# A mixed two-layer network: in the expert stages POOL makes all the query-key products of batches 2 and 3, and the last expert's chunks are interleaved

## The chip, the cores and the metric

The kernel runs on one core of one Trainium2 chip. The metric is the device time of one launch in microseconds. The kernel before took 2796.73 us, the median of 3 runs (2793.65 to 2797.88).

## What is computed

The reference runs eight blocks over an input of 4096 tokens of 128 numbers, each with a residual sum: a selective scan, a small feed-forward block, causal multi-query attention, the feed-forward block again, causal single-head attention, an expert layer, full attention with 16 heads, and the same expert layer again. Both expert layers are the part that the change touches. Cut to what matters, one of them is:

```python
def _L1_ffn_ref(hidden_states, ...):          # hidden_states: S=4 rows (the batches), B=1024, H=128
    ln1 = _ln(hidden_states, ln1_weight, ln1_bias)
    qkv = (ln1 @ qkv_weight.T).reshape(S, B, N_KV, (Q_PER_KV + 2) * HEAD_DIM)
    q, k, v = ...                              # 16 heads of 8; 8 heads of keys and values
    scores = jnp.einsum('sbhd,tbhd->bhst', q, k) / jnp.sqrt(jnp.float32(HEAD_DIM))
    attn = jax.nn.softmax(jnp.where(causal[None, None], scores, NEG), axis=-1)
    attn_out = jnp.einsum('bhst,tbhd->sbhd', attn, v).reshape(S, B, H)
    hidden_after_attn = hidden_states + attn_out @ proj_weight.T
    x = _ln(hidden_after_attn, ln2_weight, ln2_bias).reshape(-1, H)
    probs = jax.nn.softmax(x @ router_weight, axis=-1)
    top_p, top_i = jax.lax.top_k(probs, TOP_K)         # 8 experts, 2 choices, normed
    ...                                                # a slot for each choice, capacity 1280
    act = jax.nn.gelu(jnp.einsum('ech,ehf->ecf', exp_in, moe_w1), approximate=False)
    exp_out = jnp.einsum('ecf,efh->ech', act, moe_w2)
    ...                                                # weighted and added back to its token
    return hidden_after_attn + moe.reshape(S, B, H)
```

The attention here goes across the four batches, not along a sequence: batch r attends to batches 0 to r, for each of the 1024 places and each head alone. So batch 0 has one score per head and place, batch 3 has four.

## The kernel before

The program is written by hand, engine by engine: each stage opens a block with one stream of instructions for each of SyncE, POOL (GpSimd), ScalarE, VectorE and TensorE, and semaphores tie them together. Nothing reorders them later. Stages are separated by a barrier of all engines. The expert layer is the function `experts`, run as `moe5` after five stages and as `moe7` at the very end, with the full attention between them.

**Its first half** treats one batch (8 tiles of 128 tokens) after another; in the code a batch is a "row" r. TensorE turns the normed tiles (`turn` of kind A), ScalarE takes them, TensorE multiplies them by the qkv weights, and VectorE or ScalarE take the result into `QKV` (`take_q`, 16 pieces, four for each batch). Then for each batch r:

- `products(r)`: r + 1 element-wise products of 128x1024 numbers, the queries of batch r by the keys of batch t (helper `product`, L1576). `POOL_PRODUCTS` says which t POOL makes; VectorE makes the others. Before, POOL makes t = 0 of batches 2 and 3.
- `scores(r)` on VectorE: a wait on `multiplied` for POOL's products, one long reduction (L1871) over all products of the batch, the maximum, the subtraction.
- `exps(r)` on ScalarE (L1764), then `weights(r)` on VectorE: sum, reciprocal, and the weighted values (helper `weighted`, L1580). Of batch 1, `POOL_VALUES` gives t = 0 to POOL.
- TensorE turns and adds up the weighted values (`turn` of kind C, L2072, which waits on both `valued_dve` and, for batch 1, `valued_pool`), ScalarE takes them, TensorE projects them (L2102), `attended(r)` on VectorE adds them to the residual and makes the moments, `scale_row(r)` turns these into scale and shift.
- The normed tiles go through TensorE again (kind R, L2108) for the router's logits. `choose(r)` on VectorE finds two experts for each token in some twenty small instructions and signals `chosen`. TensorE's `counts(r)` (L2119 to L2126) counts the tokens ahead of each. `slots(r)` on VectorE (L1952 to L1961) makes the slot numbers and signals `slotted`.
- `send(r)` on POOL (L1703) scatters the batch's tiles to the experts' lists in memory: 16 indirect DMAs, each generated by POOL.

Three orders matter below. On POOL the stream is `products(2)`, `values(1)`, `send(0)`, `products(3)`, `send(1)`, `send(2)`, `send(3)`. On TensorE `attended_then(r)` puts `counts(r - 1)` behind the turns C of batch r:

```python
turn(("C", r, 0))
turn(("C", r, 1))
counts(r - 1)
use(("C", r, 0))
use(("C", r, 1))
```

And on VectorE, `slots(r)` waits for `counts(r)` before it signals `slotted`.

**The second half** starts when all 64 scatters have landed. For each of 8 experts TensorE turns the gathered rows, makes the hidden layer (`hidden`, L2184, 12 groups in three chunks of 4, 4 and 2 tiles), and the outputs (`outputs`, L2196, in the same chunks). ScalarE applies the gelu, VectorE scales the outputs into `y` (L2027), and POOL scatters them (L1721, one indirect DMA for a tile, ten for an expert). After the last scatter SyncE reads everything back and VectorE adds it up.

## Time and profile before

| What | Value |
|---|---|
| median of the runs | 2796.73 us (2793.65 to 2797.88) |
| the profiled execution, its own time | 2793.16 us |
| its span, first to last instruction | 2791.4 us |
| mean granted clock of TensorE | 0.918 |
| busy: TensorE matmul, VectorE, ScalarE, POOL | 2320.7, 1989.0, 1532.9, 876.0 us |
| first expert stage, from VectorE's first norm | from about 1357 to 1704 us |
| second expert stage | from 2444.7 us to the end |
| POOL's products L1576: 4 in all, on `moe_even` and `moe_odd` | 4.9 and 4.8 us |

The page of the profile gives shares of the whole span, and these say little here: the two expert stages are some 700 of 2791 us. What a change in them is worth is read from the timelines of the stage, engine by engine, and from the chain of work that ended last. In the timelines a line is the start, the duration, the engine, the line of the code, the operation, what it writes and reads with the shapes, how many such instructions are merged, and in brackets how long the engine stood idle before and what ended that. A duration holds the time that an instruction stood blocked at its start.

### The profile page before, as it was taken

The page shows a single profiled execution, that of the slowest core. Times are in us where ns is not written, and L with a number is a line of the kernel's source. Part 1 is how long each engine was busy: PE and PEld are TensorE (multiplying, and loading weights), DVE is VectorE, ACT ScalarE, POOL GpSimd, SP SyncE. Part 2 cuts the span into 40 slices and gives each one's busy share as a digit, 9 for nine tenths or more (in the row PEclk, how much of TensorE's full clock was granted, in tenths as well). Part 3 has the DMA queues.
Part 4 walks back from the last instruction along what each step waited for, and adds up shares of the span by engine and source line. Part 5 has one row for each costly group of instructions (what it writes and reads, how often), then busy time and mean ns, then how long its engine had stood idle before and what let it go on. Part 6 is the DMA issues. An engine that isn't in the chain of part 4 may idle for free. (4 is left out here: it accounts for less than half of the span.)

```text
span 2791.4 us, 41723 instructions
## 1 busy us (share of the span) xinstructions
PE 2320.7 (83%) x15744; PEld 1134.9 (41%) x15744; DVE 1989.0 (71%) x3793; ACT 1532.9 (55%) x2071; POOL 876.0 (31%) x942
## 2 busy tenths in 40 slices
PE   6887579999999999778754992999999999964695
PEld 2232334344344444356553770222223222254474
DVE  7999857578677777655683226999999999577232
ACT  6776365656556555343431321588888888752231
POOL 4666311011011011020154542571533601135444
PEclk8999789999999999989866995899999999976898
DMA  3000000000000000000202312303122131021323
GB/s 110 0 0 1 20 1 1 1 1 1 1 1 1 1 1 1 3 4 1 79 32 60 106 59 81 65 13 65 25 43 43 30 60 16 9 91 36 88 91 126
DMA packets 167336, 95.32 MB, mean 34 GB/s; under 512 B 111457, under 2 KB 151649, under 8 KB 167137
## 3 DMA queue, kind: packets, MB, share of 16 engines
q1 hardware_dynamic: 157920, 73.50, 10.8%
q0 software_dynamic: 9216, 19.15, 2.0%
q8 instruction: 126, 2.06, 0.3%
q14 instruction: 74, 0.60, 0.1%
HBM read 32.42 MB, written 35.03 MB: 24 GB/s over the span
## 5 line engine op out<-in xcount | busy, mean ns | idle before, releaser
L2653 DVE TENSOR_REDUCE full_mxh<-full_p 128x1 f32<-128x512 f32 x1024 | 623.1, 681 | 32.7 <-PE full_p L2744 32.4
L2588 ACT ACTIVATE full_PT<-full_p 128x1024 f32<-128x1024 f32 x512 | 524.1, 1024 | 131.7 <-PE full_p L2756 119.5
L2744 PE MATMUL full_p<-full_KT,full_QT 48*128 48x512 bf16 x1024 | 349.7, 395 | 20.4 <-issue 15.6
L1035 DVE TENSOR_TENSOR mqa_sums<-mqa_sums,mqa_pT 128x1024 f32<-128x1024 f32 x224 | 309.1, 1420 | 59.7 <-ACT mqa_pT L945 47.1
L2773 PE MATMUL full_pO<-full_PT,full_V 128*9 128x256 f32 x4096 | 317.5, 382 | 10.6 <-ACT full_OT L2570 7.7
L945 ACT ACTIVATE mqa_pT<-mqa_pS 128x1024 f32<-128x1024 f32 x224 | 220.9, 1024 | 178.8 <-PE mqa_pS L1200 134.8
L2756 PE MATMUL full_p<-full_QM,full_KT 64*128 64x512 bf16 x1024 | 310.1, 383 | 0.8 <-DVE full_mxh L2653 0.8
L1200 PE MATMUL mqa_pS<-mqa_qT,mqa_kT 128*128 128x512 f16 x1152 | 278.5, 380 | 0.0
L853 POOL TENSOR_TENSOR mqa_q<-mqa_qn,mqa_q 128x1024 f16<-128x1024 f32 x32 | 76.3, 2385 | 637.4 <-DVE mqa_q L1011 637.4
L1821 ACT ACTIVATE moe_QKV<-moe_ps 128x512 f32<-128x512 f32 (+1 forms) x192 | 99.1, 526 | 257.6 <-PE moe_ps L2184 256.1
L1218 PE MATMUL mqa_pO<-mqa_pT,mqa_kv 128*64 128x512 f32 x896 | 217.6, 607 | 0.0
L1721 POOL DMA_INDIRECT parts<-moe_y,moe_place x160 | 153.2, 957 | 186.1 <-DVE moe_y L2027 142.2
L393 POOL TENSOR_TENSOR scan_dBu<-scan_Bs,scan_du 128x1024 f32<-128x1024 f32 x64 | 150.8, 2358 | 93.7 <-DVE scan_state L491 69.6
L1200 PEld LDWEIGHTS mqa_pS<-mqa_qT,mqa_kT 128*128 128x128 f16 x1152 | 103.0, 98 | 186.6 <-issue 64.3
L1703 POOL DMA_INDIRECT rows_in<-moe_X,moe_slot_in x128 | 130.9, 1022 | 93.6 <-DVE moe_slot_in L1961 56.4
L491 DVE TENSOR_TENSOR_SCAN scan_state<-scan_dA,scan_dBu 128x1024 f32<-128x1024 f32 x64 | 146.4, 2288 | 17.4 <-ACT scan_dA L587 14.8
L2001 DVE TENSOR_SCALAR moe_QKV<-moe_ps,moe_ln2w,moe_ln2b 128x512 f32<-128x512 f32 (+1 forms) x48 | 32.1, 717 | 160.6 <-PE moe_ps L2172 160.5
L2196 PE MATMUL moe_ps<-moe_W,moe_QKV 128*128 128x128 f32 x1280 | 145.6, 275 | 0.0
L2196 PEld LDWEIGHTS moe_ps<-moe_W,moe_QKV 128*128 128x128 f32 x1280 | 144.3, 192 | 0.1
L2756 PEld LDWEIGHTS full_p<-full_QM,full_KT 64*128 64x128 bf16 x1024 | 56.9, 94 | 210.4 <-issue 186.6
L2184 PE MATMUL moe_ps<-moe_QKV,moe_W 128*128 128x512 f32 (+1 forms) x384 | 142.2, 527 | 0.0
L2744 PEld LDWEIGHTS full_p<-full_KT,full_QT 48*128 48x128 bf16 x1024 | 90.3, 93 | 108.9 <-DVE full_mxh L2653 84.0
(440 smaller groups left out, 3873.0 us busy)
## 6 DMA issues: line engine op xcount, KB each, us to landing
moe_rows<-rows_in SPq DMA_DIRECT2D x32, 264.0 KB, 4.7
moe_W<-in_moe_w SPq DMA_DIRECT2D x32, 256.0 KB, 3.1
parts<-zeros SPq DMA_DIRECT2D x32, 256.0 KB, 4.3
rows_in<-zeros SPq DMA_DIRECT2D x20, 264.0 KB, 5.1
moe_HA<-parts SPq DMA_DIRECT2D x8, 512.0 KB, 6.6
moe_odd<-parts SPq DMA_DIRECT2D x8, 512.0 KB, 7.3
parts<-moe_y,moe_place POOLq DMA_INDIRECT x160, 2.2
moe_rows<-rows_in SPq DMA_DIRECT2D x16, 132.0 KB, 4.7
```

The source lines that it names most:

```text
L393: pool.tensor_tensor(dBu[:, n % 2, :], Bs[:, n % 2, :], du[:, b % 2, :], ALU.mult)\
L945: act.activation(exps(g, half).rearrange("p a c -> p (a c)"), pS[:, half].rearrange("p a c -> p (a c)"), ACT.Exp, scale=16.0 / UNIT ** 2). ...
L1035: dve.tensor_tensor(total, total, exps(g, half), ALU.add).then_inc(s["summed"], 1)
L1200: ins = pe.matmul(pS[:, half, c, :], kT[:, b % 2, v, bass.ts(kt, P)], qT[:, qt, HB * half + 4 * c:HB * half + 4 * c + 4, :].rearrange("p h ...
L1218: ins = pe.matmul(pO[64 * par:64 * par + 64, half, :], kv[:, b % 2, kt, DH:2 * DH], exps(g, half)[:, par, :], start=(kt == 0), stop=(kt == ...
L1721: pool.indirect_dma_start(out=ex.parts, out_offset=bass.IndirectOffsetOnAxis(ap=place[:, u, t:t + 1], axis=0), in_=y[:, u, t, :], in_offse ...
L2196: ins = pe.matmul(ps[:, 6 + m % 2, bass.ts(j, D)], hT[:, f, bass.ts(t0 + j, P)], W2[:, u, f, :], start=(f == 0), stop=(f == FC - 1))
L2588: act.activation(PT[:, j % 4, :], p2[:, 2 * (j % 2):2 * (j % 2) + 2, :].rearrange("p a c -> p (a c)"), ACT.Exp).then_inc(s["exped"], 1)
L2653: dve.tensor_reduce(mxh[:, u % 2, j // 2, 1 - j % 2, half:half + 1], bank_of(key), AX.X, ALU.max)\
L2744: pe.matmul(bank_of(key), QT[rows, b % 2, pr, bass.ts(qt, P)], KT[rows, b % 2, pr, bass.ts(half, 512)], start=True, stop=True).then_inc(s[ ...
L2756: ins = pe.matmul(p2[:, 2 * par + half, :], KT[rows, b % 2, pr, bass.ts(kt, P)], QM[rows, u % 2, bass.ts(half, 512)], start=True, stop=True)
L2773: ins = pe.matmul(pO[32 * c:32 * c + DH + 1, bass.ts(part, 256)], V1[:, b % 2, kt, 2 * pr + par, :], PT[:, (2 * kt + par) % 4, 512 * half ...
```

## The change

Five edits, all inside `experts`, so each acts twice in a launch:

- `POOL_PRODUCTS` gives POOL all three products of batch 2 and all four of batch 3. POOL's stream keeps its order. VectorE's calls of `products(2)` and `products(3)` go.
- On VectorE `slots(0)` thereby follows `choose(0)`, and `slots(1)` follows `choose(1)`.
- On ScalarE `exps(2)` moves behind `norm(3)`, the takes of batch 3 and its `take_q`.
- On VectorE the memset of `t` ahead of the first moments goes (`t` is written by the next instruction anyway).
- On TensorE the last expert's chunks are interleaved: the hidden layer of chunks 0 and 1, the outputs of chunk 0, the hidden layer of chunk 2, the outputs of chunks 1 and 2.

```diff
-    POOL_PRODUCTS = {1: (), 2: (0,), 3: (0,)}
+    POOL_PRODUCTS = {1: (), 2: (0, 1, 2), 3: (0, 1, 2, 3)}
...
                 hidden(1)
                 take(*C(1))
-                exps(2)
                 norm(3)
                 take(*A(3))
                 take_q(12, 13, 14, 15)
+                exps(2)
                 routed(1)
...
                 mean, var, t = (core.tmp[:, k, :] for k in range(3))
-                step(dve.memset(t, 0.0))
                 moments(dve, step, core.stats, D, mean, var, t, 0.0)
...
                 choose(0)
-                products(2)
                 slots(0)
                 scores(2)
...
                 choose(1)
-                products(3)
                 slots(1)
                 scores(3)
...
-                for e in range(NE):
+                for e in range(NE - 1):
                     hidden(e)
-                    if e + 1 < NE:
-                        rows_turned(e + 1)
+                    rows_turned(e + 1)
                     outputs(e)
+
+                last = NE - 1
+                hidden(last, (0, 1))
+                outputs(last, (0,))
+                hidden(last, (2,))
+                outputs(last, (1, 2))
```

POOL's stream in the expert stage, between the copy of the first values and the scatters. L1576 is a product of queries and keys, L1580 the weighted values of batch 1, L1703 a `send`:

```order
 L1683 COPY moe_first<-moe_QKV 128x1024
-L1576 TENSOR_TENSOR moe_even<-moe_QKV 128x1024
+L1576 TENSOR_TENSOR moe_even<-moe_QKV 128x1024 x3
 L1580 TENSOR_TENSOR moe_odd<-moe_E,moe_QKV 128x1024
 L1703 DMA rows_in<-moe_X,moe_slot_in 18432x132 x16
-L1576 TENSOR_TENSOR moe_odd<-moe_QKV 128x1024
+L1576 TENSOR_TENSOR moe_odd<-moe_QKV 128x1024 x4
 L1703 DMA rows_in<-moe_X,moe_slot_in 18432x132 x48
```

The weighted values of batch 1 now stand behind three products in place of one, and the last 48 scatters behind four in place of one.

VectorE's stream around the end of `choose(0)` before (L1944 is its last instruction, L1952 to L1961 are `slots(0)`, L1871 begins `scores(2)`):

```order
L1944 SCALAR_TENSOR_TENSOR moe_X<-moe_second,moe_X 128x8
L1576 TENSOR_TENSOR moe_even<-moe_QKV 128x1024 x2
L1952 TENSOR_SCALAR moe_room<-moe_ps 128x64
L1953 TENSOR_TENSOR moe_base<-moe_ps,moe_ebase 128x64
L1955 TENSOR_TENSOR moe_kept<-moe_hot,moe_room 128x128
```

and the same place in the changed kernel, whose lines stand one higher:

```order
L1943 SCALAR_TENSOR_TENSOR moe_X<-moe_second,moe_X 128x8
L1951 TENSOR_SCALAR moe_room<-moe_ps 128x64
L1952 TENSOR_TENSOR moe_base<-moe_ps,moe_ebase 128x64
L1954 TENSOR_TENSOR moe_kept<-moe_hot,moe_room 128x128
L1955 TENSOR_REDUCE moe_keep<-moe_kept 128x16
```

The two products between the choice and the slots are gone; around `choose(1)` it is three.

TensorE's end of the stage in the changed kernel (L2182 is the hidden layer, L2195 the outputs; before, the last twelve matmuls of the hidden layer stood ahead of all 40 of the outputs):

```order
L2182 MATMUL moe_ps<-moe_QKV,moe_W 128x512 x8
L2195 MATMUL moe_ps<-moe_W,moe_QKV 128x128 x16
L2182 MATMUL moe_ps<-moe_QKV,moe_W 128x256 x4
L2195 MATMUL moe_ps<-moe_W,moe_QKV 128x128 x24
L1600 UNCONDITIONAL_BRANCH
```

The outputs of chunk 0 come ahead of the hidden layer's chunk 2.

## Rows read from the trace of the kernel before

**Rows 1.** The chain that ended last, second expert stage: start us, us, engine, what
```profile
2526.70 4.43 DVE moe_E L1871
...
2547.67 9.22 PE moe_ps L2072 x64
...
2559.77 0.96 POOL rows_in L1703
...
2756.49 1.14 DVE moe_y L2027 x4
```

**Rows 2.** POOL's timeline: start us, us, line, operation, [idle <-releaser]
```profile
2480.46 2.50 POOL L1576 TENSOR_TENSOR moe_even<-moe_QKV 128x1024 f32<-128x1024 f32 x1 [18.17 <-ACT moe_QKV L1759]
2482.92 2.94 POOL L1580 TENSOR_TENSOR moe_odd<-moe_E,moe_QKV 128x1024 f32<-128x1024 f32 x1
2495.29 1.07 POOL L1703 DMA_INDIRECT rows_in<-moe_X,moe_slot_in  x1 [9.44 <-DVE moe_slot_in L1961]
...
2516.02 0.96 POOL L1703 DMA_INDIRECT rows_in<-moe_X,moe_slot_in  x1 [0.30 <-issue]
2517.01 2.38 POOL L1576 TENSOR_TENSOR moe_odd<-moe_QKV 128x1024 f32<-128x1024 f32 x1
```

**Rows 3.** VectorE's timeline, the same stretch
```profile
2444.73 0.09 DVE L1827 MEMSET tmp<- 128x32 f32 x1 [0.98 <-PEq L101]
...
2480.75 3.29 DVE L1580 TENSOR_TENSOR moe_odd<-moe_E,moe_QKV 128x1024 f32<-128x1024 f32 x1
...
2492.22 0.23 DVE L1952 TENSOR_SCALAR moe_room<-moe_ps 128x64 f32<-128x64 f32 x1
...
2516.67 2.81 DVE L1928 TENSOR_TENSOR moe_hot<-moe_e,moe_idx 128x64 f32<-128x64 f32 x1
...
2520.87 3.50 DVE L1576 TENSOR_TENSOR moe_odd<-moe_QKV 128x1024 f32<-128x1024 f32 x3
```

**Rows 4.** TensorE's timeline, the same stretch
```profile
2486.00 5.75 PE L2072 MATMUL moe_ps<-ident,moe_odd 128*128 128x128 f32 x32 [0.48 <-POOL moe_odd L1580]
2491.59 0.19 PE L2119 MATMUL moe_ps<-moe_sel,moe_before 128*128 128x64 bf16 x1
```

**Rows 5.** Windows of 0.8 us: TensorE's granted clock is the third column from the right
```profile
2490.00:2490.80 0.80, 0.80 (x8) 0.80 (x8) 0.80 (x1) 0.39 (x1) 0.00 (x0) 0.95 0.00 0
2551.00:2551.80 0.80, 0.80 (x6) 0.80 (x6) 0.53 (x4) 0.29 (x1) 0.00 (x0) 0.67 0.00 0
2608.80:2609.60 0.80, 0.80 (x2) 0.34 (x1) 0.56 (x5) 0.22 (x1) 0.00 (x0) 0.53 0.00 0
```

**Rows 6.** POOL's and VectorE's timelines in the multi-query attention
```profile
691.28 2.79 POOL L858 TENSOR_TENSOR mqa_nrm<-mqa_nrm,mqa_g2row 128x1024 f32<-128x1024 f32 x1 [5.55 <-ACT mqa_nrm L895]
694.15 3.22 POOL L863 TENSOR_TENSOR X<-X,mqa_nrm 128x1024 f32<-128x1024 f32 x1
...
693.64 4.82 DVE L1035 TENSOR_TENSOR mqa_sums<-mqa_sums,mqa_pT 128x1024 f32<-128x1024 f32 x2 [1.77 <-ACT mqa_pT L945]
```

**Rows 7.** POOL's and VectorE's timelines, two sends beside VectorE's values
```profile
2511.23 1.96 POOL L1703 DMA_INDIRECT rows_in<-moe_X,moe_slot_in  x1 [0.30 <-issue]
...
2508.87 3.50 DVE L1580 TENSOR_TENSOR moe_even<-moe_E,moe_QKV 128x1024 f32<-128x1024 f32 x3
```

**Rows 8.** ScalarE's timeline, the fourth row's norm and the last of its takes
```profile
2499.64 3.17 ACT L1586 ACTIVATE moe_nrm<-X,moe_sh,moe_rr 128x128 f32<-128x128 f32 x8
...
2509.22 0.60 ACT L1759 ACTIVATE moe_QKV<-moe_ps 128x512 f32<-128x512 f32 x1 [0.36 <-PE moe_ps L2092]
```

**Rows 9.** VectorE's timeline, first expert stage: the first row's slots
```profile
1403.31 0.23 DVE L1952 TENSOR_SCALAR moe_room<-moe_ps 128x64 f32<-128x64 f32 x1 [0.20 <-PE moe_ps L2126]
```

**Rows 10.** The last expert: TensorE's, VectorE's and POOL's timelines
```profile
2744.12 8.76 PE L2184 MATMUL moe_ps<-moe_QKV,moe_W 128*128 128x512 f32 x24
...
2760.06 1.13 DVE L2027 TENSOR_SCALAR moe_y<-moe_ps,moe_gate 128x128 f32<-128x128 f32 x4 [2.45 <-PE moe_ps L2196]
...
2762.94 0.96 POOL L1721 DMA_INDIRECT parts<-moe_y,moe_place  x1 [0.30 <-issue]
```

More of the change, by code:

```diff
@@ L2173, in rows_turned, with hidden @@
                         ins.then_inc(s["turned"], 1)
-                def hidden(e):
+                def hidden(e, chunks=(0, 1, 2)):
                     u = e % 2
                     pe.wait_ge(weights_loaded[u], 32 * (e // 2) + 32)
-                    for c, (t0, n) in enumerate(CH):
+                    for c in chunks:
+                        t0, n = CH[c]
                         pe.wait_ge(s["x_copied"], 3 * e + c + 1)
@@ L2185, in hidden, with outputs @@
                                       start=True, stop=True).then_inc(s["h_made"], 1)
-                def outputs(e):
+                def outputs(e, chunks=(0, 1, 2)):
                     u = e % 2
-                    for c, (t0, n) in enumerate(CH):
+                    for c in chunks:
+                        t0, n = CH[c]
                         m = 3 * e + c
```

## The prediction

> **What bounds the kernel now.** I read the chain that ended last first, for the second expert stage. The reader is to see four things in it [rows 1]: the long reduction of `scores(3)` at 2526.70, the turns of the weighted values of batch 3 at 2547.67, the first scatter of `send(2)` at 2559.77, and the last expert's first scaled outputs at 2756.49. Whatever moves `scores(3)` moves everything behind it. Then I read POOL's and VectorE's timelines side by side, since the change shifts work between these two. POOL looks free: it stands idle 18.17 us before its first product and 9.44 us before `send(0)` [rows 2]. But it has its two orders in the stream: the values of batch 1 stand behind the products of batch 2, and the products of batch 3 behind the 16 scatters of `send(0)`, which take from 2495.29 to 2517.01.
>
> **POOL and VectorE block each other.** The product on POOL takes 2.38 us [rows 2], the same product on VectorE 3.50 / 3 = 1.17 us [rows 3]. While POOL's product ran from 2517.01 to 2519.39, a tiny VectorE instruction with two inputs in SBUF took 2.81 us, to 2519.48, where one of 64 columns takes 0.23 [rows 2, 3]. The values at 2480.75 took 3.29 us beside the product at 2480.46, to 2484.04 [rows 2, 3]. Where both have work in line, they take turns: two POOL operations in a row, 2.79 and 3.22 us, beside two VectorE sums that took 4.82 us together [rows 6]. The first sum waited for POOL's first operation (694.07), POOL's second for that sum (695.2) and then ran 2.2 us to 697.37, the second sum waited for it and ended at 698.46. The Trainium skill, "SBUF — State Buffer", section "Who interferes with whom", has the same: a VectorE instruction with two SBUF inputs and a GpSimd instruction that reads SBUF exclude each other. By that rule, the trace agrees (2.81 us for some 0.2).
>
> **Term 1, the slots of batch 0 come later.** Second stage, the clock of the rows. POOL's first product ends at 2482.96, VectorE's values at 2484.04 as before. The second product waits for these and ends 2.2 us later, 2486.2; one small instruction of `choose(0)` (0.2) slips in, the third product ends at 2488.6; another slips in, and the values of batch 1 follow. These ran to 2485.86 before [rows 2], 1.82 us after VectorE let go at 2484.04. Now they end at 2490.6: 4.7 us later. `choose(0)` suffers meanwhile: two of its instructions wait for POOL, some 3.6 us, but it still ends at 2493.4.
>
> TensorE's turns of batch 1 waited for exactly POOL's values (2486.00, idle 0.48, released by POOL) and `counts(0)` stands behind them, at 2491.59 [rows 4]. So the counts come 4.7 us later. And TensorE now idles 5.2 us instead of 0.48 ahead of the turns. Its granted clock was 0.50 (1.2 GHz) from the start of the turns until about 2490.05 [rows 5], 4.05 of the 5.6 us. The turns of batch 3 began at 2547.67 at 0.50 and had full clock (2.4 GHz) from about 2551.5, 3.9 us on; the expert loop, behind 27 us of idling, got it about 4.8 us on, near 2609.55 [rows 1, 5]. The bounds: 3.9 us on, which is no loss, and never, where the 1.55 us at full clock take twice that, +1.5. I take 4.8 us: 0.75 more at half speed costs +0.4.
>
> Before, VectorE reached `slots(0)` at 2492.22 [rows 3], 0.2 us behind the counts, since it was making products; in the first stage the counts came last, by the same 0.20 us [rows 9]. Taking the two products away there is therefore worth 0.2 us and not 2.4. Slots(0): +4.7 + 0.4 - 0.2 = **+4.9 us**.
>
> **Term 2, from there to `scores(3)`.** Before, 2526.70 - 2495.29 = 31.4 us from the first scatter. VectorE's own chain filled this time, with its three products (3.5) and the 2.6 us for which POOL's product blocked it. Both go. But POOL's chain is as long: 21.7 us of scatters [rows 2], then four products of 2.38 (9.5; what slips in between is paid for by the 0.2 that a product behind a wait saves), then the last two instructions of `slots(1)`, which wait for the fourth product, about 0.4. That is 31.6: **+0.2 us**. VectorE's saved six microseconds turn into a wait for `multiplied`. The turns of batch 2 don't come last: the values end 4.9 us later, 2517.3 (2512.37 before [rows 7]), 48 turns are done by some 2525, and `slots(1)` then crawls between POOL's products to 2531.8. Bounds of the term: four products at 2.2 each, the net time behind a wait [rows 6], give 0.7 less, -0.5; four that each lose another 0.3 to VectorE give +1.4.
>
> ScalarE's edit costs nothing and gives nothing. The norm of batch 3 waited behind `exps(2)` until 2499.64 and the last take ended at 2509.82 [rows 8]. Now the block can start once the projected turns are taken, near 2497, and ends near 2507; `exps(2)` behind it is still ahead of its use, as the values of batch 2 began at 2508.87 [rows 7] and now begin 4.9 us later. POOL doesn't want batch 3 before 2521.9. That early readiness is the cover; without it, a late `exps(2)` would cost what it is late.
>
> From `scores(3)` on, the same instructions follow in the same order, on VectorE, then TensorE, then 32 scatters; they move as one block.
>
> **Term 3, the end.** The last expert's first outputs no longer wait for the hidden layer's chunk 2. The layer takes 8.6 us from 2744.12 to the outputs' start at 2752.72 (its row of 8.76 overlaps them) [rows 10], for 8 groups of 512 columns and 4 of 256, or 20 units of 256; chunk 2 is 4 of them, 1.7 us. POOL could start 1.7 us earlier. Its fifth scatter (2762.94 [rows 10]) would come at 2761.2, but needs the second chunk of `y`, ready as before at 2760.06 + 1.13 = 2761.19, plus the 0.27 that POOL takes to wake: 2761.46. **-1.5 us.** Bounds 0 and -1.7. The memset: 0.09 us and its step [rows 3], **-0.1 us**.
>
> **Sum.** Second stage +4.9 + 0.2 - 1.5 - 0.1 = +3.5 us. In the first stage POOL's products meet VectorE a little otherwise and the values come 4.4 later; +3.4 by the same steps. Together **+6.9 us**. Against the profiled execution: 2793.16 + 6.9 = 2800.1. The median of the runs lies 3.6 above that execution, so the forecast is 2796.7 + 6.9 = **2803.6 us**. What a measurement of this kernel can tell from no change is about 0.2%, 5.6 us; the forecast lies just beyond it.
>
> **Rivals.**
>
> *A: slower by less, within 0.2%.* POOL's four products of batch 3 take 2.2 each in a row, as behind a wait [rows 6], and not 2.38: -0.7 a stage, +5.5 in all, 2802.2. Against it: the lone product of this very shape took 2.38 [rows 2]. A second way to the same place: beside VectorE's values a scatter took 1.96 in place of 0.96 [rows 2, 7], and `send(0)` 21.7 us in place of 20.2; if the two don't meet again, it is 1.5 us shorter a stage, 2800.6, and with the first 2799.2. The Trainium skill, "SBUF — State Buffer", section "Who interferes with whom", infers that a two-input operation doesn't hold up the writing of descriptors; by it `send(0)` would take those 20.2 us. By that rule, the trace disagrees: 1.96 us, so I keep 21.7. Chance of either, 0.27.
>
> *B: faster.* POOL is no bound, and VectorE's relief counts. The place is the wait for `multiplied` ahead of `scores(3)`, the price six products of p us on POOL: a stage costs 3.5 - 6 x (2.38 - p). It is zero at p = 1.8, and faster by over 0.2% needs p under 1.33, about VectorE's own pace of 1.17. At p = 1.2 it would be -3.6 a stage, 2789.6. For it: POOL's 18 us of idling. Against it: no POOL operation of this size in the rows takes under 2.1 net. Chance 0.08.
>
> *C: slower by more.* TensorE keeps half clock through the turns of batch 1 (+1.1 over my value), products lose time to VectorE's small instructions (+1.2), and the interleaving brings nothing (+1.5): up to +3.8 a stage, 2811. A typical mix of these gives 2808. Chance 0.13.
>
> *D: the change doesn't do what it says.* The streams show each move, so this gets no chance of its own.
>
> **How the numbers follow.** The forecast has 0.52. Of it, a tenth or so lies under 5.6 us. Slower by over 0.2%: 0.47 + 0.13 = 0.60; within 0.2%: 0.27 + 0.05 = 0.32; faster: 0.08. The range reaches from 2798.0 (A with both its ways, and a little for the measurement) to 2810.0 (C but for its extreme).
>
> **What would show it.** Right: POOL's three products of batch 2 in a row, its values of batch 1 ending 4 to 5 us later, TensorE's turns of batch 1 waiting for them; a VectorE wait ahead of `slots(0)` of some 3.5 us; L1871 of batch 3 starting right behind POOL's fourth product; the stage from the first norm to the last scatter of `send(3)` longer by 5, and the end shorter by 1.5. Wrong: `scores(3)` released by VectorE's own work, products under 2 us, or small VectorE instructions that run through beside POOL's products.

## The result, and the profile after

| | before | after |
|---|---|---|
| median of five runs | 2795.95 us (2793.65 to 2797.88) | 2806.28 us (2804.43 to 2810.73) |
| ratio, 95% interval | | 1.0038 [1.0025, 1.0051] |
| span of the profiled execution | 2791.4 us | 2803.5 us |
| its own time | 2793.16 us | 2805.29 us |
| mean granted clock of TensorE | 0.918 | 0.916 |

The kernel became slower by 10.3 us in the medians; 6.9 were predicted. The median of before is here one of five runs; the forecast of 2803.6 us started from 2796.73, the median of three, and lies 2.7 us under the measured one. To compare the stages I count from VectorE's first norm in each (1361.85 and 2449.55 us before, 1361.87 and 2456.92 after). `slots(0)` stands for the start of its first instruction, `scores(3)` for the start of its long reduction:

| us after the stage's first norm | before, 1st / 2nd stage | after, 1st / 2nd stage | difference |
|---|---|---|---|
| POOL's first product starts | 29.61 / 30.91 | 29.73 / 30.05 | +0.1 / -0.9 |
| POOL's values of batch 1 end | 35.36 / 36.31 | 39.86 / 40.18 | +4.5 / +3.9 |
| `slots(0)` | 41.46 / 42.67 | 45.56 / 46.03 | +4.1 / +3.4 |
| `scores(3)` | 76.06 / 77.15 | 82.20 / 82.59 | +6.1 / +5.4 |
| last scatter of `send(3)` ends | 149.92 / 151.03 | 156.51 / 156.98 | +6.6 / +6.0 |
| last scatter of the last expert ends | 319.54 / 320.66 | 324.87 / 325.38 | +5.3 / +4.7 |

The chain of work that ended last, second stage of the kernel after (start us, us, engine, what):

```profile
2486.97 8.22 POOL moe_even L1576 x3
2495.18 1.93 POOL moe_odd L1580
2497.24 5.41 PE moe_ps L2069 x32
2505.26 3.36 DVE moe_E L1870
...
2527.25 9.93 DVE moe_X L1943
2539.51 4.43 DVE moe_E L1870
...
2560.47 9.76 PE moe_ps L2069 x64
2573.10 0.96 POOL rows_in L1703
```

Two rows are new beside those of before [rows 1]. POOL's three products and its values of batch 1 now stand on the chain, as predicted. And then a single instruction, L1943 of `choose(1)`, for 9.93 us: it was not predicted. POOL's timeline of the same stretch:

```profile
2486.97 8.22 POOL L1576 TENSOR_TENSOR moe_even<-moe_QKV 128x1024 f32<-128x1024 f32 x3 [17.44 <-ACT moe_QKV L1759]
2495.15 1.95 POOL L1580 TENSOR_TENSOR moe_odd<-moe_E,moe_QKV 128x1024 f32<-128x1024 f32 x1
2506.03 1.07 POOL L1703 DMA_INDIRECT rows_in<-moe_X,moe_slot_in  x1 [8.93 <-DVE moe_slot_in L1960]
...
2527.76 9.37 POOL L1576 TENSOR_TENSOR moe_odd<-moe_QKV 128x1024 f32<-128x1024 f32 x4
2539.75 1.00 POOL L1703 DMA_INDIRECT rows_in<-moe_X,moe_slot_in  x1 [2.62 <-DVE moe_slot_in L1960]
```

VectorE's, beside it:

```profile
2487.67 1.97 DVE L1879 TENSOR_TENSOR moe_E<-moe_E,moe_den 128x256 f32<-128x256 f32 x1
2489.67 3.28 DVE L1580 TENSOR_TENSOR moe_odd<-moe_E,moe_QKV 128x1024 f32<-128x1024 f32 x1
2493.38 1.89 DVE L1918 SCALAR_TENSOR_TENSOR moe_cand<-moe_dist,moe_e 128x64 f32<-128x64 f32 x1
2495.56 1.62 DVE L1920 TENSOR_TENSOR moe_hot<-moe_e,moe_idx 128x64 f32<-128x64 f32 x1
...
2499.90 0.18 DVE L1943 SCALAR_TENSOR_TENSOR moe_X<-moe_second,moe_X 128x8 f32<-128x8 f32 x1
2502.95 0.23 DVE L1951 TENSOR_SCALAR moe_room<-moe_ps 128x64 f32<-128x64 f32 x1 [2.87 <-PE moe_ps L2123]
...
2527.25 9.92 DVE L1943 SCALAR_TENSOR_TENSOR moe_X<-moe_second,moe_X 128x8 f32<-128x8 f32 x1
2537.20 0.23 DVE L1951 TENSOR_SCALAR moe_room<-moe_ps 128x64 f32<-128x64 f32 x1
2539.51 4.42 DVE L1870 TENSOR_REDUCE moe_E<-moe_odd 128x512 f32<-128x4096 f32 x1
```

The two timelines are read against each other. In the first half the engines take turns: L1918 and L1920 get in between two POOL operations, each late by some 1.5 us. In the second half they don't. The 8-column L1943 took 0.18 us in `choose(0)`; in `choose(1)` it started at 2527.25, half a microsecond ahead of POOL's recorded products, and ended at 2537.17, with the last of the four (2527.76 + 9.37 = 2537.13). In the first stage the same instruction took 10.04 us. Only behind it could `slots(1)` run, 2537.20 to 2539.5, and `scores(3)` behind that.

TensorE's turns of batch 1 and the counts, beside [rows 4]:

```profile
2497.24 5.41 PE L2069 MATMUL moe_ps<-ident,moe_odd 128*128 128x128 f32 x32 [5.68 <-POOL moe_odd L1580]
2502.49 0.19 PE L2116 MATMUL moe_ps<-moe_sel,moe_before 128*128 128x64 bf16 x1
```

and windows of 0.8 us behind the start of these turns (the granted clock is the third column from the right, as in [rows 5]):

```profile
2499.00:2499.80 0.80, 0.80 (x6) 0.80 (x5) 0.71 (x5) 0.00 (x0) 0.00 (x0) 0.50 0.00 0
2500.00:2500.80 0.80, 0.80 (x6) 0.80 (x6) 0.08 (x1) 0.00 (x0) 0.00 (x0) 0.63 0.00 0
2501.00:2501.80 0.80, 0.80 (x9) 0.80 (x9) 0.00 (x0) 0.50 (x1) 0.00 (x0) 1.00 0.00 0
```

TensorE waited 5.68 us for POOL's values, where it had waited 0.48. The clock rose from 0.50 (1.2 GHz) to 1.00 (2.4 GHz) about 3.35 us after the turns began (0.63 x 0.8 us in the middle window puts it at 2500.59), sooner than the 4.05 us of before, and the turns took 5.41 us and not 5.75.

The end of the last expert: TensorE's outputs, VectorE's scaled outputs of the chunks, POOL's scatters:

```profile
2769.85 5.52 PE L2195 MATMUL moe_ps<-moe_W,moe_QKV 128*128 128x128 f32 x48
...
2768.32 1.13 DVE L2024 TENSOR_SCALAR moe_y<-moe_ps,moe_gate 128x128 f32<-128x128 f32 x4 [9.83 <-PE moe_ps L2195]
2773.62 1.12 DVE L2024 TENSOR_SCALAR moe_y<-moe_ps,moe_gate 128x128 f32<-128x128 f32 x4 [4.17 <-PE moe_ps L2195]
...
2769.73 0.96 POOL L1721 DMA_INDIRECT parts<-moe_y,moe_place  x1 [3.48 <-DVE moe_y L2024]
...
2775.03 0.96 POOL L1721 DMA_INDIRECT parts<-moe_y,moe_place  x1 [0.55 <-DVE moe_y L2024]
```

The fifth scatter waits for the second chunk, as predicted: 2773.62 + 1.12 = 2774.74, and 0.29 until POOL starts.

### The profile page after: what moved, and what is told of

Same layout as the page of the kernel before. It is cut to its first block and busy times, and to the rows that moved or that the text cites. A ratio compares the mean times of both kernels' runs of the same rounds, so it can differ in the third digit from the quotient of the medians.

```text
span 2803.5 us, 41674 instructions
## 1 busy us (share of the span) xinstructions
PE 2321.8 (83%) x15703; PEld 1137.4 (41%) x15744; DVE 1999.9 (71%) x3781; ACT 1534.1 (55%) x2071; POOL 900.1 (32%) x952
## 5 line engine op out<-in xcount | busy, mean ns | idle before, releaser
L2657 DVE TENSOR_REDUCE full_mxh<-full_p 128x1 f32<-128x512 f32 x1024 | 622.7, 678 | 33.1 <-PE full_p L2748 32.8
L1703 POOL DMA_INDIRECT rows_in<-moe_X,moe_slot_in x128 | 130.9, 1023 | 83.8 <-DVE moe_slot_in L1960 46.6
L2195 PE MATMUL moe_ps<-moe_W,moe_QKV 128*128 128x128 f32 x1280 | 145.9, 275 | 0.0
L2195 PEld LDWEIGHTS moe_ps<-moe_W,moe_QKV 128*128 128x128 f32 x1280 | 144.7, 192 | 1.1 <-issue 1.0
L2182 PE MATMUL moe_ps<-moe_QKV,moe_W 128*128 128x512 f32 (+1 forms) x384 | 143.1, 529 | 0.0
L2509 POOL TENSOR_TENSOR full_Z<-full_OS,full_osum 128x64 f32<-128x64 f32 x64 | 18.0, 302 | 370.3 <-DVE full_osum L2649 369.9
```

The lines of the kernel that those rows point to most:

```text
L1703: pool.indirect_dma_start(out=ex.rows_in, out_offset=bass.IndirectOffsetOnAxis(ap=slot_in[:, c, t:t + 1], axis=0), in_=X2[:, t, :], in_off ...
L2182: pe.matmul(ps[:, 2 + f, 0:n * P], W1[:, u, bass.ts(f, P)], xT[:, t0 * P:(t0 + n) * P], start=True, stop=True).then_inc(s["h_made"], 1)
L2195: ins = pe.matmul(ps[:, 6 + m % 2, bass.ts(j, D)], hT[:, f, bass.ts(t0 + j, P)], W2[:, u, f, :], start=(f == 0), stop=(f == FC - 1))
L2657: dve.tensor_reduce(mxh[:, u % 2, j // 2, 1 - j % 2, half:half + 1], bank_of(key), AX.X, ALU.max)\
```

## The experiments

Milestones are us after the stage's first norm, first / second stage. A ratio is to the kernel before, timed on the same chip in alternation; kernels without one ran once. Those are better compared by their milestones than by their time: the first expert stage's first norm, ahead of which no edit acts, stands anywhere from 1361.2 us (e5) to 1365.2 us (e3 and e12).

**The parts apart.** First the edits that the prediction priced below nothing, alone on the kernel before: the interleaved end and no memset (e1_end_only).

```diff
-                step(dve.memset(t, 0.0))
...
-                for e in range(NE):
+                for e in range(NE - 1):
...
+                hidden(last, (0, 1))
+                outputs(last, (0,))
+                hidden(last, (2,))
+                outputs(last, (1, 2))
```

> The kernel before with the interleaved last expert and without the memset, nothing else. Theory (the three terms add up): the last expert's first scatter 1.4 to 1.5 us earlier after the stage's first norm, the last one 1.2 to 1.3 earlier, about -1.3 to -1.5 us a stage, -2.7 us in all. Rival (the interleaving brings nothing, since POOL waits for the second chunk anyway): under 0.3 us a stage.

Measured: 2792.05 us against 2794.61, ratio 0.9991 [0.9982, 1.0]. `scores(3)` at 76.11 / 76.61, the last scatter of the last expert over at 318.19 / 319.01, 1.35 and 1.65 earlier than before. Counted from the last scatter of `send(3)`, where the edited part begins, it is 1.44 and 1.60. The milestones show that the interleaving does what it should; the whole time alone would not, as its interval reaches 1.0.

Then the changed kernel with only one of the two batches of products on POOL (e3_batch2_only, e4_batch3_only; VectorE's call for the other batch comes back, ahead of the slots).

```diff
-    POOL_PRODUCTS = {1: (), 2: (0, 1, 2), 3: (0, 1, 2, 3)}
+    POOL_PRODUCTS = {1: (), 2: (0, 1, 2), 3: (0,)}
...
                 choose(1)
+                products(3)
                 slots(1)
```

> The changed kernel with VectorE making products 1 to 3 of batch 3 again. Theory: slots(0) stays late (45.6 to 46.0 us after the norm), but slots(1) no longer stands behind four products, so from slots(0) to scores(3) it takes about what VectorE's chain needs, 34.6 us as before or less, and not 36.6: some 2 us less a stage than the changed kernel. Rival (POOL's chain of scatters and the choice fill the time anyway): no difference.

```diff
-    POOL_PRODUCTS = {1: (), 2: (0, 1, 2), 3: (0, 1, 2, 3)}
+    POOL_PRODUCTS = {1: (), 2: (0,), 3: (0, 1, 2, 3)}
...
                 choose(0)
+                products(2)
                 slots(0)
```

> The changed kernel with VectorE making products 1 and 2 of batch 2 again, and POOL all four of batch 3. Theory: slots(0) back at 41.5 to 42 us after the norm; a single small VectorE instruction blocked for some 10 us through POOL's four products; 36.6 us from slots(0) to scores(3) as in the changed kernel; a stage some 4 us shorter than the changed one and about 0.5 longer than the one before. Rival: slots(0) stays late although POOL has only one product of batch 2.

Measured:

| | time | `slots(0)` | `scores(3)` | between the two |
|---|---|---|---|---|
| changed kernel | 2806.28 | 45.56 / 46.03 | 82.20 / 82.59 | 36.6 / 36.6 |
| e3, batch 2 alone on POOL | 2800.94 | 46.76 / 46.64 | 79.92 / 79.74 | 33.2 / 33.1 |
| e4, batch 3 alone on POOL | 2799.26 | 41.66 / 42.0 | 78.27 / 78.57 | 36.6 / 36.6 |
| before | 2795.95 | 41.46 / 42.67 | 76.06 / 77.15 | 34.6 / 34.5 |

The loss falls into two pieces, one ahead of `slots(0)` and one behind it. (e3's values of batch 1 end at 40.39 / 39.51, about as in the changed kernel; its `slots(0)` stands 6.4 and 7.1 us behind them and not 5.7 and 5.9, and the cause of this difference stays open.) Batch 2's products make `slots(0)` late, and behind it e3 takes no longer (33.2 / 33.1) than e5 below, where POOL makes only one of them; batch 3's cost 3.5 us between `slots(0)` and `scores(3)` against e3, and 2.0 against before. The difference of 1.5 between these two is ScalarE's edit, which e3 has and before has not: the next run shows it alone. At the last scatter of the last expert e4 stands 1.8 and 1.1 us behind the kernel before, where 0.5 was expected.

**ScalarE's edit alone** (e5_exps_only: the kernel before with `exps(2)` behind the takes of batch 3).

```diff
-                exps(2)
                 norm(3)
                 take(*A(3))
                 take_q(12, 13, 14, 15)
+                exps(2)
```

> The kernel before with exps(2) behind the takes of batch 3, nothing else. Theory 1 (what I now expect; in the kernel before, ScalarE's block for batch 3 ended at 2509.82 and held up the second half of the tiles of batch 1 and with them the router's logits): choose(1) starts 1.5 us earlier, ends before POOL's product of batch 3 takes VectorE's port, and slots(1) and scores(3) come 2 to 5 us earlier a stage. Theory 2 (the prediction's: the edit costs nothing and gives nothing): no time moves by over 0.3 us.

Measured: 2792.24 us, `scores(3)` at 74.52 / 75.81, that is 1.5 and 1.3 earlier, the last send over at 148.94 / 150.31 (1.0 and 0.7 earlier), the last expert at 319.08 / 320.36. `choose(1)` starts 1.7 and 1.6 earlier. The prediction's theory, that nothing moves, falls; the other one had expected 2 to 5 us, and got less. VectorE's and POOL's timelines:

```profile
2515.68 2.94 DVE L1944 SCALAR_TENSOR_TENSOR moe_X<-moe_second,moe_X 128x8 f32<-128x8 f32 x1
2518.66 3.50 DVE L1576 TENSOR_TENSOR moe_odd<-moe_QKV 128x1024 f32<-128x1024 f32 x3
...
2516.21 2.38 POOL L1576 TENSOR_TENSOR moe_odd<-moe_QKV 128x1024 f32<-128x1024 f32 x1
```

POOL's one product still takes its toll on a small instruction (2.94 us), but all of it lies earlier. So where VectorE's own chain bounds `scores(3)`, the edit is worth 1.4 us there, of which 0.5 and 0.3 are left at the last scatter of the last expert. In the changed kernel POOL's row bounds `scores(3)`, so the gain should be buried there; the changed kernel without this edit was not run.

**The order on POOL** (e2_values_first: the changed kernel with the values of batch 1 ahead of the three products).

```diff
-                products(2)
                 values(1)
+                products(2)
                 pool.wait_ge(core.cleared, ...)
```

> The changed kernel with POOL's values of batch 1 ahead of its three products of batch 2. Theory (the values queued behind two more products are what makes the slots of batch 0 late): slots(0) back from 45.6 and 46.0 us after the stage's first norm to about 41.5, and scores(3) 4 us earlier than in the changed kernel, -8 us in all, near 2798. Rival 1 (the products' blocking of VectorE is the loss, wherever they stand): slots(0) stays at 44 or later. Rival 2 (the products of batch 2, now behind the values, make scores(2) late): slots(0) at 41.5 but scores(2) more than 2.5 us behind it.

Measured: 2799.35 us, ratio 1.0017 [1.0008, 1.0026]. The values end at 34.22 in both stages, earlier than ever, but `slots(0)` comes at 43.96 / 43.97: all but where rival 1 has it (44 or later) and far from the theory's 41.5. `scores(3)`, at 80.56 / 80.52, is 1.6 and 2.1 earlier than in the changed kernel, and not 4. VectorE's and POOL's timelines:

```profile
2488.45 1.38 DVE L1918 SCALAR_TENSOR_TENSOR moe_cand<-moe_dist,moe_e 128x64 f32<-128x64 f32 x1
...
2490.12 2.04 DVE L1920 TENSOR_TENSOR moe_hot<-moe_e,moe_idx 128x64 f32<-128x64 f32 x1
2492.20 2.29 DVE L1922 SCALAR_TENSOR_TENSOR moe_prob<-moe_hot,moe_prob 128x64 f32<-128x64 f32 x1
...
2487.38 7.02 POOL L1576 TENSOR_TENSOR moe_even<-moe_QKV 128x1024 f32<-128x1024 f32 x3
```

The products now lie beside `choose(0)`, and three of its instructions wait, each to the end of one product: 5.0 us net of some 0.7. POOL lost nothing (7.02 / 3 = 2.34). About half of what `slots(0)` had lost was queueing of the values; the other half comes back as blocking when the products stand behind them.

**Why L1943 waits for all four.** Three theories: *Timing*, that it only arrived at the wrong moment; *Size*, that a narrow instruction doesn't get in where a 64-column one does; *Run*, that nothing gets into an unbroken row of products. e6_gates_early makes the gate's three instructions in the middle of `choose`, so that another instruction meets the row.

```diff
                     step(dve.tensor_reduce(second[:], by_e(prob[:]), AX.X, ALU.max))
+                    step(dve.tensor_scalar(total[:], second[:], 1.0, None, ALU.add))
+                    step(dve.reciprocal(extra(2), total[:]))
+                    step(dve.scalar_tensor_tensor(out=extra(3), in0=second[:], scalar=1.0, in1=extra(2),
+                                                  op0=ALU.subtract, op1=ALU.mult))
```

> The changed kernel with the gates (L1942, L1943) made in the middle of choose, so that the small instruction that was blocked through four products no longer stands there; the first two-input instructions that meet the products are the sum of acc (8 columns) or those of slots(1) (128 columns). Theory Timing (an instruction that is refused when POOL's run of products begins is refused for the whole run; one that comes in the middle is let in at the next gap): slots(1) goes on between the products, as in the prediction's step, and scores(3) starts 0.4 us behind the fourth product, 2 us earlier than in the changed kernel. Theory Run (POOL's four products in a row with no wait between them let nothing in, whatever comes and when): slots(1) again ends 2.3 us behind the fourth product and scores(3) gains nothing.

Measured: 2810.63 us, `scores(3)` at 83.49 / 82.65. The next narrow two-input instruction, the sum of the counts (L1942, bf16), took the place, beside POOL's 9.39 us from 2532.89:

```profile
2532.50 9.80 DVE L1942 TENSOR_TENSOR moe_acc<-moe_acc,moe_more 128x8 bf16<-128x8 bf16 x1
```

e7_gate_late moves L1943 into `slots`, behind its first two instructions, so that it meets the row in the middle.

```diff
                     dve.wait_ge(s["c_taken"], r + 1)
+                    step(dve.scalar_tensor_tensor(out=extra(3), in0=second[:], scalar=1.0, in1=extra(2),
+                                                  op0=ALU.subtract, op1=ALU.mult))
                     step(dve.tensor_tensor(kept[:], hot[:], for_both(room), ALU.mult))
```

> The changed kernel with the small instruction L1943 (8 columns, two inputs) moved into slots, behind the first two instructions of it, so that for batch 1 it comes while POOL's products of batch 3 run. Theory Timing: it waits for one product at most (under 2.5 us) and the rest of slots(1) goes on between products. Theory Size (an instruction of 8 columns loses the port each time): it waits through all products that are left, 5 us or more. Theory Run: the same wait as by Size, and in e6 too, where nothing of 8 columns is left there.

Measured: 2806.53 us, `scores(3)` at 81.94 / 84.46. VectorE's and POOL's timelines:

```profile
2534.86 0.21 DVE L1950 TENSOR_TENSOR moe_base<-moe_ps,moe_ebase 128x64 f32<-128x64 f32 x1
2535.11 4.78 DVE L1953 SCALAR_TENSOR_TENSOR moe_X<-moe_second,moe_X 128x8 f32<-128x8 f32 x1
...
2530.49 9.35 POOL L1576 TENSOR_TENSOR moe_odd<-moe_QKV 128x1024 f32<-128x1024 f32 x4
```

It came near the end of the second of the four products and waited past two gaps between products, to the end of the row (2539.89 against 2539.84). In the first stage it took 5.54 us, likewise past two gaps. Timing falls. The instruction just ahead of it also has two inputs, but one of them in `moe_ps`, which is PSUM and not SBUF: beside the same row it took its usual 0.21 us. e9_gate_last puts L1943 near the end of `slots`, so that the 128-column `kept` meets the same place; e10_wide_first puts a 64-column product of two SBUF tiles, whose result nothing reads, ahead of L1943.

```diff
                     step(dve.tensor_tensor(keep[:], keep[:], trash[:, :, tiles], ALU.mult))
+                    step(dve.scalar_tensor_tensor(out=extra(3), in0=second[:], scalar=1.0, in1=extra(2),
+                                                  op0=ALU.subtract, op1=ALU.mult))
```

> As the changed kernel, but VectorE's last instruction of choose (8 columns, two inputs from SBUF) stands near the end of slots, so that what reaches POOL's run of four products in the middle of it is the 128-column product kept = hot x room, at the place where e7's 8-column instruction had waited 4.78 us for the end of the run. Theory Size (a wide two-input instruction gets in at the next gap between two of POOL's products, a narrow one does not): kept starts and ends within one product, under 3 us, the second 128-column one waits for one product again, slots(1) is over before POOL's fourth product ends or within 1 us after it, and scores(3) comes 1 to 2.5 us earlier than in the changed kernel, about 34.5 to 35.5 us behind slots(0) (changed: 36.6). Theory Run (whatever meets an uninterrupted run of products waits for its end): kept is busy 4 us or more and ends with the run, scores(3) at 36 to 37 behind slots(0).

```diff
                     step(dve.reciprocal(extra(2), total[:]))
+                    step(dve.tensor_tensor(cand[:], cand[:], e8[:], ALU.mult))
                     step(dve.scalar_tensor_tensor(out=extra(3), in0=second[:], scalar=1.0, in1=extra(2),
```

> The changed kernel with one instruction more on VectorE, straight ahead of the 8-column scalar_tensor_tensor that was busy 9.92 and 10.04 us: a 64-column product of two SBUF tiles whose result nothing reads afterwards. Nothing is left out. Theory Size: the 64-column one is busy 1.5 to 3.5 us (it gets in at the first gap between POOL's products), and the 8-column one behind it is then busy 6 us or more, to the end of the four. Theory Run: the 64-column one itself is busy 8 us or more, and the 8-column one behind it about 0.1 us. By either, scores(3) and the time stay within 0.3 us of the changed kernel's, since the two together last as long as POOL's four products.

Measured: 2805.28 and 2805.25 us. e9, VectorE's and POOL's timelines:

```profile
2531.67 5.62 DVE L1952 TENSOR_TENSOR moe_kept<-moe_hot,moe_room 128x128 f32<-128x128 f32 x1
...
2527.75 9.38 POOL L1576 TENSOR_TENSOR moe_odd<-moe_QKV 128x1024 f32<-128x1024 f32 x4
```

e10:

```profile
2527.45 10.00 DVE L1943 TENSOR_TENSOR moe_cand<-moe_cand,moe_e 128x64 f32<-128x64 f32 x1
2537.48 0.17 DVE L1944 SCALAR_TENSOR_TENSOR moe_X<-moe_second,moe_X 128x8 f32<-128x8 f32 x1
...
2527.97 9.39 POOL L1576 TENSOR_TENSOR moe_odd<-moe_QKV 128x1024 f32<-128x1024 f32 x4
```

Size falls: the 128-column instruction waited 5.62 us past two gaps, the 64-column one 10.00 us, and the narrow one behind it ran in 0.17. For this row of four, Run holds, with 8, 64 and 128 columns, f32 and bf16, at the start of the row and in its middle. But it is no law of every row: in batch 2's row of three, of the same operation and shape, the waiting instruction got in at each gap, in e2 and in the changed kernel, in both stages. What sets the two rows apart was not settled. They differ in their number of products, in the buffer they write (`moe_even`, `moe_odd`) and in what POOL did ahead of them (batch 3's row follows 16 scatters without a pause, 2526.78 + 0.96 to 2527.76). e9's `scores(3)` came 0.3 us earlier than the changed kernel's, at 81.93 / 82.26: the part of `slots(1)` ahead of `kept` had slipped out of the queue. e10's stood at 82.33 / 83.60, in the second stage 1.0 later than expected; POOL's first product had started 1.05 late there, ahead of the added instruction.

**Better versions.** e8_slots_first keeps the split of before, with the interleaved end, no memset, late `exps(2)`, POOL's values first and `slots(0)` ahead of VectorE's products.

```diff
-                products(2)
                 values(1)
+                products(2)
...
                 choose(0)
-                products(2)
                 slots(0)
+                products(2)
```

> The kernel before with its own split of the products, and with the three edits that cost nothing: interleaved last expert, no memset, exps(2) late; besides, POOL's values of batch 1 ahead of its product of batch 2, and slots(0) ahead of VectorE's products of batch 2. Theory: slots(0) about 1 to 2 us earlier than before (40 to 41 us after the norm), scores(3) 3 to 5 us earlier, the end 1.4 us shorter: -4 to -6 us a stage, -8 to -12 in all. Rival (POOL's 21.7 us of scatters and its product bound the way to scores(3), so only the earlier slots(0) and the end count): -2.5 to -3.5 us a stage, -5 to -7 in all.

Measured: 2792.03 us, ratio 0.9986 [0.9977, 0.9995]. `slots(0)` at 40.26 / 42.18, `scores(3)` at 75.39 / 77.90: of the 3 to 5 us expected there, 0.7 in one stage, and a loss of 0.75 in the other. `choose(0)` began as before (34.77 / 36.09 against 34.65 / 36.08), but `scores(2)` 1.2 and 1.9 later, since VectorE makes its two products only behind `slots(0)`. (This profile is of the slowest of e8's runs, 2797.62 us, so its milestones say less than the others'.) e11_end_exps is the sum of the two edits that had paid alone, e1 and e5; e12 adds the order of the slots for the first row.

```diff
-                step(dve.memset(t, 0.0))
...
-                exps(2)
                 norm(3)
                 take(*A(3))
                 take_q(12, 13, 14, 15)
+                exps(2)
...
+                hidden(last, (0, 1))
+                outputs(last, (0,))
+                hidden(last, (2,))
+                outputs(last, (1, 2))
```

> The kernel before with the interleaved end, without the memset, and with the exponentials of batch 2 behind the last take: the three parts that e1 and e5 showed to cost nothing. Theory: the two gains lie at different places and add up: scores(3) 1.3 to 1.5 us earlier than before (74.6 and 75.8 us behind the stage's first norm), last place of the last expert over at about 317.9 and 318.9 us, where e1 had 318.19 and 319.01 with before's 319.54 and 320.66 less 1.3: so 0.3 to 1.0 us under e1 in a stage, and the time 2790 to 2792 us, 0.9975 to 0.9995 of before. Rival: what scores(3) gains is lost again at batch 3 of TensorE's turns or in POOL's queue, and the last place ends where e1's does, within 0.3 us; ratio 0.9985 to 1.000.

```diff
                 choose(0)
-                products(2)
                 slots(0)
+                products(2)
```

> e11 with the change's order of slots for the first row alone: slots(0) ahead of the products of batch 2 on VectorE, the split of the products as before and POOL's values of batch 1 behind its one product. Theory: slots(0) does not have to wait for VectorE's products, so sends to experts start 3 to 4 us earlier, but scores(2) waits for slots(0) and so comes at the same time or up to 0.5 us later; scores(3) stays within 0.5 us of e11, since what is computed up to there is the same work, and the time is the same as e11's within 1 us. Rival: the earlier scatters slow VectorE's products of batch 2 (they share what POOL's descriptor writing needs), and scores(3) is 1 us or more later than e11's, the time 2792 to 2794.

Measured: e11 2789.26 us (2787.51 to 2793.49, ten runs), ratio 0.9981 [0.9971, 0.999]; e12 2792.91 us, ratio 0.9986 [0.9977, 0.9995]. e11 has `scores(3)` at 74.70 / 74.32 and the last scatter over at 317.85 / 317.25. That is 0.34 and 1.76 under e1, where 0.3 to 1.0 was expected. So the two gains add at least in part, but the first stage lies at the edge of the rival's 0.3, and the intervals of e11, e1, e8 and e12 overlap. e11 has the lowest median measured; that it is better than e1 by the whole time isn't shown. e12 met its rival in the number, but not in the mechanism: its `scores(3)` came at 75.74 / 78.37. VectorE's timeline at `slots(0)`, e12 and then e11:

```profile
1405.78 0.22 DVE L1951 TENSOR_SCALAR moe_room<-moe_ps 128x64 f32<-128x64 f32 x1 [1.65 <-PE moe_ps L2125]
...
1408.09 2.36 DVE L1576 TENSOR_TENSOR moe_even<-moe_QKV 128x1024 f32<-128x1024 f32 x2
```

```profile
1400.31 2.36 DVE L1576 TENSOR_TENSOR moe_even<-moe_QKV 128x1024 f32<-128x1024 f32 x2
1402.89 0.23 DVE L1951 TENSOR_SCALAR moe_room<-moe_ps 128x64 f32<-128x64 f32 x1 [0.22 <-PE moe_ps L2125]
```

The two products take 2.36 us in both, so the scatters beside them don't slow them. They had filled the wait for TensorE's counts; with `slots(0)` ahead, VectorE idles 1.65 us instead of 0.22, and makes them afterwards. In the first stage `choose(0)` began 34.78 us after the norm in e12 and 34.66 in e11. `slots(0)` came 0.9 earlier, the 2.4 us of products stood behind it, and `scores(2)` came 1.5 later: that covers the 1.04 by which `scores(3)` is late. In the second stage `scores(3)` is 4.05 late, but 1.8 of this stood already at POOL's first product (31.09 against 29.30), ahead of what e12 moves. At the last scatter e12's first stage is over 0.8 us earlier than e11's (317.06 against 317.85), its second 2.6 later, and its profile is again of the slowest of its runs. What the order of the slots costs in whole time is thus not settled by these two.

## Why the prediction was right, and where it missed

**What was right.** The sign, and the first half of the mechanism: POOL's two orders. The values of batch 1 end late, TensorE's turns wait for them (5.68 us, 5.2 foretold), the counts and `slots(0)` come late, and VectorE's saved products turn into idle time ahead of `slots(0)` (2.87 us, some 3.5 foretold). That POOL's row of four, at 2.34 us each, bounds `scores(3)` was right too, but not how: there was no wait for `multiplied`. VectorE stood blocked beside the row, and its own `slots(1)` behind the row released `scores(3)`, which the prediction had listed among the signs of being wrong. e3 and e4 show each half of the loss by itself. `send(0)` took its 21.7 us again (2506.03 to 2527.74), with one of its scatters at 1.97 us beside VectorE's values, so the second way of rival A didn't occur. POOL's idle time before the change was no room for more work: it lay where its next input was not yet there. The rule of the Trainium skill that the prediction used, "SBUF — State Buffer", section "Who interferes with whom" (two-input VectorE instructions and GpSimd's reads exclude each other), holds in this trace: the 8-column instruction took 9.92 us beside POOL's row and 0.18 without it.

**Term 1** (predicted +4.9): +4.1 / +3.4, or +4.0 / +4.2 counted from POOL's first product, which had started 0.9 late in the second stage of before. The values were late by 4.4 / 4.7 by that count, against 4.7 foretold. The clock's part (+0.4) didn't show: it rose sooner after the longer idle time, and the turns took 0.34 us less. So the step that put TensorE's rise at 4.8 us after the start, from the rows behind long idling, did not hold for these turns.

**Term 2** (predicted +0.2): +2.0 in both stages. This is the step that failed. "The last two instructions of `slots(1)`, which wait for the fourth product, about 0.4" and "`slots(1)` then crawls between POOL's products": it rested on the turn-taking of [rows 6], in which two waiting engines alternate, carried over to four products in a row. Nothing crawled. One VectorE instruction stood for the whole row, and all nine of `slots(1)`, 2.3 us, came behind it: 1.9 us more than the 0.4 of the tail. The products' pace (2.34) gave 0.1 back. The prediction's reserve for products slowed by VectorE's small instructions, in the bounds and in rival C, pointed the wrong way: POOL never lost time to them, VectorE did.

**After `scores(3)`** (predicted: one block that moves): +0.45 / +0.51 more to the end of the last send. TensorE's turns of batch 3 took 9.76 us and not 9.22 [rows 1]. Windows of 2 us, before and then after, show where:

```profile
2549.60:2551.60 2.00, 2.00 (x12) 2.00 (x12) 1.76 (x10) 1.69 (x5) 0.00 (x0) 0.52 0.00 0
```

```profile
2564.40:2566.40 2.00, 2.00 (x16) 2.00 (x15) 0.00 (x0) 0.00 (x0) 0.00 (x0) 0.74 0.00 0
```

Before, the clock was at 1.00 from about 2551.5, 3.9 us after these turns began (2547.67); in the changed kernel from about 2565.4, 5.0 us after (2560.47). The 1.1 us more at half clock are worth some 0.55 us. TensorE had idled 1.50 us ahead of the turns in both, so what moved the rise stays open.

**`exps(2)`** ("costs nothing and gives nothing"): by the argument above this may hold in the changed kernel, which was not run without it. On the kernel before it gives 1.4 us at `scores(3)` and 0.7 to 1.0 at the last send (e5). The price was worked out under a bound that another part of the same change had put up.

**Term 3** (predicted -1.5): -1.26 / -1.23, by the mechanism that was foretold, the fifth scatter waiting for the second chunk. The second chunk's outputs, taken "as before", came 0.24 us later counted from the last send (159.72 against 159.48). e1 alone, counted the same way, has -1.44 / -1.60.

**The sum.** A stage was to lose 3.4 or 3.5; the stages lost 5.3 and 4.7, 10.0 together. That the forecast came as near as it did is in part luck: term 1 came out smaller than foretold (7.5 us for both stages in place of some 9.7), and this hid more than half of what term 2 missed (4.1 in place of 0.4). The rest of the 12.1 us between the two spans lies between the stages: the second stage's first norm comes 7.35 later counted from the first stage's, where the first stage lost 5.3, so 2.0 more. e1 has 1.8 there by the same count although its first stage got shorter, e3 0.3 and e11 0.1; so it goes with no part of the change that the runs can name, and it stays open. It makes the profile's difference larger than that of the medians, 10.3.

## What to carry to other kernels

An engine that idles is not free room: ask what it idles for, and what would then stand in its queue ahead of the thing that others wait for. POOL work that reads SBUF in an unbroken row can hold a tiny two-input VectorE instruction for the whole row, so put such rows beside VectorE work with one input (in e2 the reduction L1919 took its usual 0.22 us beside a running product), or keep them to one operation. When a bundle of edits loses, time the edits that touch nothing of the loss alone: here the interleaved end, the memset and `exps(2)` were worth keeping, 0.9981 [0.9971, 0.999] together. Of the last, the milestones show a gain, while its share of the whole time isn't clear of the noise.

## What the runs showed of the hardware that was not expected

- Beside POOL's row of four products (9.35 to 9.39 us), VectorE instructions with two SBUF inputs took 9.92, 10.04, 9.80 and 10.00 us when they came at its start, and 4.78 to 5.70 us when they came in its middle (e7, e9): always to the end of the row, whatever their width (8, 64, 128 columns). An instruction with one of its two inputs in PSUM took 0.21 us beside the same row (e7). Beside the row of three, others took 0.9 to 2.3 us, each to the end of one product. What decides between the two is open.
- The blocked instruction's recorded start lay 0.4 to 0.6 us ahead of the recorded start of POOL's first product (2527.25 against 2527.76, and 2532.50 against 2532.89). By the records it came ahead of the products, and still waited; POOL's last scatter was running at that moment (2526.78 to 2527.74).
- POOL's products ran at 2.34 us each in a row and 2.38 alone, and small VectorE instructions that waited beside them cost POOL nothing (three in 7.02 us in e2). VectorE's large one did: the three products of the changed kernel took 8.22 us, 1.2 more, beside VectorE's values of 128x1024.
- TensorE's clock came up 3.35 us after the start of its turns behind 5.68 us of idling, and 4.05 us after behind 0.48 us; behind 1.50 us of idling it was 3.9 us in one kernel and 5.0 in the other. More idling did not mean a later rise, and equal idling did not mean the same one.
